# Order of the work in a Householder tridiagonalisation step on four engines

## The edit

The diagonal of the step (Db) is written after the new column and the scale, where it stood before the column. The reflector is written once by VectorE, and ScalarE writes a copy of it times -2 in place of the second copy; the columns D_COL and GAP_COL change places, and the factors of the gap and of mcol change with them, so that mcol becomes a subtraction. GpSimd waits for the new column before its second update of A. TensorE waits for the doubled reflector ahead of the dot products.

```diff
--- before.py
+++ after.py
@@ -55,7 +55,7 @@
      BN_SHIFTED, Z_SQUARED, Z_INV_NORM, LOW_END, BELOW, CHOSEN, LAMBDA, SMALLEST, MINUS_LAMBDA,
      FIRST_SIGN, FIRST_HEAVIER, HEAVIER_SIGN, SIGN, COLUMNS) = range(23)
     (HALF_SIGN, INV_S, SIGNED_HALF_S, INV_ROOT, ROOT, INV_U1, INV_NORM, V_COL, V_GUARDED, SHARE, GAP, CHANGE) = range(12)
-    GAP_COL, D_COL, U_BESIDE, U_HAT, U_AGAIN, COLUMN_A, A_COLUMN, UNIT, ZERO = range(9)
+    D_COL, GAP_COL, U_BESIDE, U_HAT, U_TWICE, COLUMN_A, A_COLUMN, UNIT, ZERO = range(9)
 
     ctx = ExitStack()
     with ctx:
@@ -253,6 +253,7 @@
         inv_u1_ready = sem("inv_u1_ready")
         guarded = sem("guarded")
         beside_ready = sem("beside_ready")
+        twice_ready = sem("twice_ready")
         scale_ready = sem("scale_ready")
         root_ready = sem("root_ready")
         v_ready = sem("v_ready")
@@ -442,7 +443,7 @@
                 if k:
                     dve.wait_ge(dve_steps, mark['second', k - 1])
                     dve.wait_ge(beside_ready, k)
-                step(ttr(scratch[0:n, 0:4], refl[0:n, GAP_COL:U_HAT + 1, n - 1], dots, change))
+                step(ttr(scratch[0:n, 0:4], refl[0:n, D_COL:U_HAT + 1, n - 1], dots, change))
                 changed = here()
                 dve.wait_ge(dve_steps, signed)
                 step(dve.tensor_tensor(signed_half_s, s_, sign, op=ALU.mult))
@@ -462,23 +463,22 @@
                 dve.reciprocal(reflect_cols[0:n, INV_U1:INV_NORM + 1], u1_norm[0:n, k, :]).then_inc(inv_u1_ready, 1)
 
                 dve.wait_ge(inv_u1_ready, k + 1)
-                dve.tensor_tensor(refl[0:r, U_HAT:U_AGAIN + 1, r - 1], am.broadcast_to([r, 2]), inv_u1[0:r].broadcast_to([r, 2]),
-                                  op=ALU.mult).then_inc(u_ready, 1)
+                dve.tensor_tensor(refl[0:r, U_HAT, r - 1:r], am, inv_u1[0:r], op=ALU.mult).then_inc(u_ready, 1)
                 dve.wait_ge(proj_done, k + 1)
                 step(stt(share, inv_norm, proj[:, 0:1], proj[:, 1:2], ALU.mult, ALU.add))
                 shared = here()
-                dve.wait_ge(inv_s_ready, k + 1)
-                step(stt(Db[0:n, k + 1:k + 2], inv_s, proj[:, 0:1], root, ALU.mult, ALU.mult))
-                measured = here()
                 dve.wait_ge(guarded, k + 1)
                 dve.wait_ge(u_ready, k + 1)
                 dve.wait_ge(dve_steps, shared)
                 stt(refl[0:r, COLUMN_A, r - 1:r], refl[0:r, U_HAT, r - 1:r], share[0:r], guard[0:r], ALU.mult, ALU.add).then_inc(a_ready, 1)
                 dve.tensor_tensor(scale_back[0:n, k + 1:k + 2], inv_norm, root, op=ALU.mult).then_inc(scale_ready, 1)
+                dve.wait_ge(inv_s_ready, k + 1)
+                step(stt(Db[0:n, k + 1:k + 2], inv_s, proj[:, 0:1], root, ALU.mult, ALU.mult))
+                measured = here()
 
                 dve.wait_ge(old_diagonal_done, k + 1)
                 dve.wait_ge(dve_steps, measured)
-                step(dve.tensor_scalar(gap_[0:r], Db[0:r, k + 1:k + 2], old_diagonal, -1.0, ALU.add, ALU.mult))
+                step(dve.tensor_scalar(gap_[0:r], Db[0:r, k + 1:k + 2], old_diagonal, 0.5, ALU.add, ALU.mult))
                 halved = here()
                 dve.wait_ge(a_ready, k + 2)
                 dve.wait_ge(scale_ready, k + 1)
@@ -945,8 +945,8 @@
                 n = N - 1 - k
                 if k:
                     pool.wait_ge(dve_steps, mark['second', k - 1])
-                    pool.tensor_scalar(mcol[0:n, :], refl[0:n, GAP_COL, n - 1:n], -0.5, refl[0:n, D_COL, n - 1:n],
-                                       ALU.mult, ALU.subtract).then_inc(nm_ready, 1)
+                    pool.tensor_tensor(out=mcol[0:n, :], in0=refl[0:n, GAP_COL, n - 1:n], in1=refl[0:n, D_COL, n - 1:n],
+                                       op=ALU.subtract).then_inc(nm_ready, 1)
                     pool.wait_ge(urow_outer_ready, k)
                     pool.tensor_tensor(out=A1[0:n, 0:n], in0=A[0:n, 0:n], in1=urow_outer[0:n, 0:n], op=ALU.subtract).then_inc(A1_ready, 1)
                     pool.wait_ge(mrow_outer_ready, k)
@@ -954,6 +954,8 @@
                     if k < STEPS:
                         pool.tensor_tensor(out=refl[0:n, A_COLUMN, n - 2:n - 1], in0=mrow_outer[0:n, n - 1:n], in1=A1[0:n, n - 1:n],
                                            op=ALU.subtract).then_inc(acol_ready, 1)
+                    if k < STEPS:
+                        pool.wait_ge(a_ready, k + 2)
                     pool.tensor_tensor(out=A[0:n, 0:n], in0=A1[0:n, 0:n], in1=mrow_outer[0:n, 0:n], op=ALU.subtract).then_inc(A_ready, 1)
                     pool.wait_ge(A_ready, k + 1)
             power(column_of(BN_INV_STD), column_of(BN_VAR_EPS), 1, 2, powed)
@@ -1041,6 +1043,7 @@
                 act.activation(reflect_cols[0:r, V_GUARDED:V_GUARDED + 1], reflect_cols[0:r, V_COL:V_COL + 1], ACT.Identity,
                                scale=-1.0, bias=deltaI[0:r, r - 1:r]).then_inc(guarded, 1)
                 act.wait_ge(u_ready, k + 1)
+                act.activation(refl[0:r, U_TWICE, r - 1:r], refl[0:r, U_HAT, r - 1:r], ACT.Copy, scale=-2.0).then_inc(twice_ready, 1)
                 act.wait_ge(scale_ready, k + 1)
                 act.activation(refl[0:r, U_BESIDE, r - 1:r], refl[0:r, U_HAT, r - 1:r], ACT.Copy,
                                scale=scale_back[0:r, k + 1:k + 2]).then_inc(beside_ready, 1)
@@ -1219,6 +1222,7 @@
                 if k:
                     te.wait_ge(acol_ready, k)
                     te.wait_ge(u_ready, k)
+                    te.wait_ge(twice_ready, k)
                 mm(bank[1][0:n, 0:6], refl[0:n, COLUMN_A, n - 1:n].broadcast_to([n, n]), refl[0:n, U_HAT:ZERO + 1, n - 1]).then_inc(dots_done, 1)
                 if k:
                     te.wait_ge(A_ready, k)

```

## The computation

```python
Ln = dinv[:, None] * Lap * dinv[None, :]          # 120 x 120
_, U = jnp.linalg.eigh(Ln)                        # the kernel: tridiagonalise, count, twisted factorisation
agg = jnp.einsum('vn,bvd->bnd', U, features)
h = jax.nn.relu(agg @ W1 + b1)
out = h @ W2 + b2
...                                               # attention over the features, batch norm
return jnp.einsum('nv,bvd->bnd', U, z) + z
```

## Baseline

| what | value |
|---|---|
| median of 3 runs | 645.88 us |
| the profiled execution: time, and span of its slowest core | 645.03 us, 643.3 us |
| spans of the 8 cores | 640.2 to 643.3 us |
| busy share of the span: PE, DVE, ACT, POOL | 65%, 87%, 50%, 35% |
| first and last scale_back of the reflector steps | 17.8 us, 304.5 us |
| chain that ended last, by engine | DVE 42%, PE 27%, POOL 13%, issue 9%, ACT 7% |
| POOL TENSOR_SCALAR mcol<-refl (L948) | 118 times, mean 284 ns |
| POOL TENSOR_TENSOR A<-A,mrow_outer (L957) | 118 times, mean 307 ns |

### One profiled run, no edit

One profiled execution on the slowest core, in us unless ns is written; L12 is line 12 of the kernel. 1 busy time (PEld: TensorE's weight loads), 2 busy tenths in 40 slices (PEclk: granted clock), 3 DMA queues, 4 the chain that ended last, 5 costly groups with the idle time before them and its releaser, 6 DMA issues.

```text
span 643.3 us, 11505 instructions; the slowest of 8 cores (640.2 to 643.3 us)
## 1 busy us (share of the span) xinstructions
PE 415.3 (65%) x2336; PEld 323.3 (50%) x2336; DVE 557.2 (87%) x3566; ACT 323.5 (50%) x1060; POOL 227.2 (35%) x713
## 2 busy tenths in 40 slices
PE   1888877776666554443278581760136999999993
PEld 1666655555444332221167571640034788888861
DVE  2888899999999999999898999999964889999982
ACT  0455454555555555554387571130003677778873
POOL 6444444444444444333334320000001144444443
PEclk9999999999999999999995576555556999999996
DMA  6900000000000000000000000000000001110112
GB/s 92 220 6 1 2 2 1 2 2 2 1 3 1 2 1 2 2 1 2 1 1 2 2 1 0 2 1 1 0 1 1 1 1 32 32 25 23 31 48 61
DMA packets 7110, 9.74 MB, mean 15 GB/s; under 512 B 2317, under 2 KB 2949, under 8 KB 7039
## 3 DMA queue, kind: packets, MB, share of 16 engines
q1 hardware_dynamic: 7039, 9.01, 6.2%
HBM read 5.07 MB, written 3.93 MB: 14 GB/s over the span
## 4 chain that ended last, share of the span: by engine, by line
DVE 42%; PE 27%; POOL 13%; issue 9%; ACT 7%; POOLq 0%; ACTq 0%; DVEq 0%
DVE inv_pivots L555 7%; DVE Qt L559 5%; PE bank L1194 5%; PE bank L1233 5%; POOL A L951 4%; ACT urow_outer L1024 4%; PE bank L1199 4%; DVE refl L383 4%; PE bank L1200 3%; PE bank L1201 3%; POOL mcol L948 3%; POOL refl L955 2%; DVE piv L640 2%; DVE reflect_cols L383 2%; DVE inv_piv L636 2%
## 5 line engine op out<-in xcount | busy, mean ns | idle before, releaser
L1045 ACT ACTIVATE refl<-refl,scale_back 118x1 f32<-118x1 f32 (+58 forms) x118 | 34.7, 294 | 86.1 <-DVE scale_back L477 86.1
L1211 PE MATMUL bank<-ident,mcol 118*118 118x118 f32 (+58 forms) x118 | 38.6, 327 | 47.6 <-POOL mcol L948 46.1
L1233 PE MATMUL bank<-ident,refl 119*119 119x119 f32 (+58 forms) x118 | 38.9, 330 | 46.2 <-POOL refl L955 45.9
L948 POOL TENSOR_SCALAR mcol<-refl 118x1 f32<-118x1 f32 (+58 forms) x118 | 33.6, 284 | 94.5 <-DVE reflect_cols L440 52.8
L555 DVE RECIPROCAL inv_pivots<-Qt 120x14 f32<-120x14 f32 x354 | 60.7, 213 | 0.3
L951 POOL TENSOR_TENSOR A<-A,urow_outer 118x118 f32<-118x118 f32 (+58 forms) x118 | 36.0, 305 | 57.1 <-ACT urow_outer L1024 57.1
L559 DVE TENSOR_TENSOR Qt<-Dl,inv_pivots 120x14 f32<-120x14 f32 x354 | 49.0, 174 | 0.0
L1194 PE MATMUL bank<-refl,reflect_cols 119*119 119x2 f32 (+58 forms) x236 | 42.8, 250 | 7.0 <-DVE reflect_cols L383 2.2
L1024 ACT ACTIVATE urow_outer<-bank,mcol 118x118 f32<-118x118 f32 (+58 forms) x118 | 36.1, 306 | 21.2 <-POOL mcol L948 19.0
L1211 PEld LDWEIGHTS bank<-ident,mcol 118*118 118x118 f32 (+58 forms) x118 | 17.5, 148 | 57.7 <-POOL mcol L948 57.0
L1233 PEld LDWEIGHTS bank<-ident,refl 119*119 119x119 f32 (+58 forms) x118 | 17.7, 150 | 56.3 <-POOL refl L955 56.2
(11 more groups left out here) (421 smaller groups left out, 1519.1 us busy)
## 6 DMA issues: line engine op xcount, KB each, us to landing
x_all<-in_x_dram SPq DMA_DIRECT2D x4, 960.0 KB, 17.8
out_dram<-o SPq DMA_DIRECT2D x16, 240.0 KB, 2.4
w_s<-in_L_gnn_W_dram SPq DMA_DIRECT2D x2, 256.0 KB
b_s<-in_L_gnn_b_dram SPq DMA_DIRECT2D x1, 240.0 KB
wo_s<-in_L_gnn_wo_w_dram SPq DMA_DIRECT2D x1, 60.0 KB
gwb<-in_L_gnn_g_w_dram SPq DMA_DIRECT2D x1, 60.0 KB
phb<-in_L_gnn_ph_w_dram SPq DMA_DIRECT2D x1, 60.0 KB
thb<-in_L_gnn_th_w_dram SPq DMA_DIRECT2D x1, 60.0 KB
```

What stands on the lines that cost most here:

```text
L948: pool.tensor_scalar(mcol[0:n, :], refl[0:n, GAP_COL, n - 1:n], -0.5, refl[0:n, D_COL, n - 1:n], ALU.mult, ALU.subtract).then_inc(nm_ready, 1)
L1045: act.activation(refl[0:r, U_BESIDE, r - 1:r], refl[0:r, U_HAT, r - 1:r], ACT.Copy, scale=scale_back[0:r, k + 1:k + 2]).then_inc(beside_re ...
L1211: te.transpose(bank[7][0:n, 0:n], mcol[0:n, :].broadcast_to([n, n]), ident[0:n, 0:n]).then_inc(mrow_done, 1)
L1233: te.transpose(bank[3][0:n, 0:n], refl[0:n, A_COLUMN, n - 2:n - 1].broadcast_to([n, n]), ident[0:n, 0:n]).then_inc(old_diagonal_done, 1)
```

## Expected

The prediction took two nearly equal loops, VectorE with TensorE and GpSimd with ScalarE, to bind the reflector steps. Minus 6.5 us at larger orders, plus 2.5 at small ones and 0.7 for collisions gave about minus 3.3: 642.6 us, range 637 to 650.

## Measured

The edit cost 1.8% of the run time.

The changed kernel takes 657.38 us (median of 4 runs), the kernel before 645.75 us beside it: a ratio of 1.0179, 95% interval 1.0159 to 1.0199, 11.6 us slower.

What follows compares the result with a forecast made beforehand.

Steps and rivals of the forecast that it cites:

- Which loops bind: In the 118 reflector steps: two loops of short dependent work, VectorE with TensorE and GpSimd with ScalarE, end nearly together.
- Directly behind share the column should start after about 0.24 us, 0.11 earlier: VectorE, order 68: without the diagonal between, the new column starts 0.24 us after share instead of 0.35 us.
- The gap after 0.45 us: VectorE: gap 0.45 us behind the column, nothing lost at order 68; at order 24 0.17 us lost, 0.10 won.
- The forecast's sum: Reflector steps: about 73 larger orders minus 6.5 us, about 40 small ones plus 2.5, collisions 0.7; net about minus 3.3 us.
- mcol's instruction: GpSimd's loop: the 284 ns instruction becomes a plain one-column subtraction like the 0.19 us one, 0.09 us less.
- The strongest way to the other side: Held update stretches the moved diagonal; gap some 0.2 us later in most steps, about 653 us; slower overall given 0.27.
- ScalarE's doubled reflector and the held update: Reflector steps: the doubled reflector should land before the column; the held update has slack before its product is used.

## Afterwards

### Why the prediction was wrong

The forecast was 642.6 us; the kernel took 657.4 us. The main cause: the instruction for the diagonal was moved out of time that VectorE could not use (between share, the scalar that the new column reads, and that column) and put in front of the gap instruction, which waits for it. That alone costs 20 us (666.1 against 645.4 us with it moved alone in the kernel before; 657.4 against 637.5 us with it moved back alone in the kernel after); the other parts of the change give 8 to 9 us of it back. (The order of a step is the size of the matrix that is left, 119 in the first of the 118 steps and 2 in the last.)

- **Which loops bind.** The prediction saw two loops that end nearly together: one through VectorE and TensorE's dot products to the next reciprocal, one through GpSimd, ScalarE and the transpose that delivers the old diagonal. The second did bind before: GpSimd's first update stands on the chain that ended last in 76 of 118 steps. After, neither does in most steps. At order 68 the dot products end at 153.50 us and the reciprocal that reads them starts at 153.70 us, because it stands behind the gap and two more instructions in VectorE's own order. This third path, share to column to diagonal to gap to the next reciprocal, takes 0.35 + 0.53 + 0.33 us at order 68, and the same within 0.02 us in the medians of all groups of orders. The sum had no term for it; it asked only whether the gap came later than before.
- **"Directly behind share the column should start after about 0.24 us, 0.11 earlier" failed.** This was the first wrong term. The 0.24 us was read off share's duration of 0.22 us as if the column waited for share alone. With nothing between them the column still starts 0.35 us after share. With the waits for the reflector and the guarded column put ahead of share the distance became 0.25 us, but share came later and the kernel took 661.6 us (one run). So the diagonal had cost the column nothing in most steps. Only where GpSimd's update stretched the diagonal (0.42 us at order 106, 0.22 us after), mostly at the orders of 95 and more, did the column gain 0.10 us (0.45 to 0.35 us), and over all steps that was 2.8 us.
- **"The gap after 0.45 us" failed.** It came 0.53 us behind the column: the diagonal came after 0.21 us as forecast, but from it to the gap that reads it took 0.32 us, not the 0.24 us assumed. With the forecast's numbers share to gap would be 0.69 us; it is 0.88 us. That is 0.19 us a step, or 22 us over 118 steps, more than the 15 us by which the forecast was off: in the large orders the next reciprocal had been held back by other things before, so a part of it had slack (gap to reciprocal 0.53 us before, 0.33 us after, at the orders 95 to 116). At the orders 55 to 74, where the forecast said 0.09 us won, 0.09 us was lost (2.434 to 2.525 us a step). At the orders 3 to 19 the loss is 0.25 us a step (2.219 to 2.469 us), where 0.08 us had been allowed. (The forecast's sum prices 73 and 40 steps, which is 113 of the 118; by its own terms the other five are worth under 0.5 us.)
- **mcol's instruction** was sized right, 284 to 186 ns, but in most steps the loop that it is on no longer binds. With the diagonal back in its old place, mcol, the doubled reflector and the held update together make the kernel 7.9 us faster than before, 637.5 us. There the shorter mcol shows: from its start to the pick of the column after next takes 1.20 us in place of 1.29 us at the orders 75 to 94, and the steps take 2.486 in place of 2.585 us; at the orders 3 to 19, where VectorE set the pace before, they take 2.21 in place of 2.22 us. How much each part gives was not tried apart.
- **The strongest way to the other side** (the held update stretches the moved diagonal, about 653 us) had the right direction and nearly the right time, by another mechanism, so that its nearness is luck. The update starts 0.09 us after the diagonal at order 106, and the diagonal takes 0.22 us. The gap came later because its input was produced later.
- **ScalarE's doubled reflector and the held update** did no harm that shows in the time, since the whole loss goes with the diagonal. But the held update did not have the slack that was forecast: at order 25 TensorE's product with A waits for it. That wait is on no step of the chain that ended last. And the forecast gave the hold no gain, where it has one: it keeps the update off the column. Before, at order 68, the column started 0.01 us behind the update and took 0.32 us; held, 0.21 us. With the diagonal moved and no hold, it took 0.40 us at order 106; from that kernel (666.1 us) to the changed one (657.4 us), column to diagonal shrank by 8.7 us in sum, so that there the gain is the hold's.

The update at order 68 in the kernel before, with the column starting at 152.74 us:

```profile
152.73 0.32 POOL L957 TENSOR_TENSOR A<-A,mrow_outer 68x68 f32<-68x68 f32 x1
```

and the product with A that waits for the update, in the kernel after at order 25:

```profile
260.16 0.15 PEld L1197 LDWEIGHTS bank<-refl,A 24*24 24x24 f32 x2 [0.17 <-POOL A L959]
```

The Trainium skill, page "SBUF — State Buffer", section "SBUF: two separate sides", says that a VectorE instruction with two SBUF inputs and a GpSimd instruction that reads SBUF take the same pair of ports by turns, each for its whole length. This case's traces agree: the diagonal of 0.42 us at order 106 before, and the column of 0.40 us, each started up to 0.03 us behind an update of 0.41 us and ended within 0.02 us of its end.

The Trainium skill, page "VectorE: DVE Perf Modes", section "The DRAIN you can't avoid", says of eight chained copies that semaphores between them cost nothing extra. With these one-column instructions it differs: ones that wait for nothing new start 0.07 to 0.14 us apart, the gap that waits for the diagonal starts 0.32 us behind it. The measurement decides here.

### What to carry to other kernels

Before an instruction is taken out from between a producer and its consumer, look at what the consumer waits for: if the distance is the same without it, it was free there. Where it goes, count the distance to its own first reader, and take that distance from a pair in the trace with the same waits, not from the producer's duration. Then follow what stands behind that reader on the same engine: it moves too. When two loops bind within a few hundredths of a microsecond, a gain counts only if both get shorter.

### What the runs showed of the hardware

- One-column VectorE instructions start 0.07 to 0.14 us apart when nothing new is waited for (diagonal 0.07 us behind the scale, scale 0.14 us behind the column). The column starts 0.25 us behind share when share is the one wait between them, and 0.35 us when the waits for the reflector and the guarded column stand there too. Two further waits there that had been met long before changed nothing (0.35 us). The gap starts 0.32 us behind the diagonal, with a second wait, for the transpose, in front; at order 25 the transpose had ended 0.10 us before the diagonal started (259.69 and 259.79 us), so that only the diagonal was open, and it was 0.32 us all the same. What makes it longer than 0.25 us stays open.
- ScalarE's copy of one column took 0.20 us with a constant scale (the doubled reflector) and 0.29 us with a scale read from a column, in the same steps.
- Some 15 of the 118 steps, at the same orders in several of the kernels, take roughly 0.1 to 0.35 us longer than their neighbours; in the kernel after that is about 4 us in all. With two more waits a step there are 9, and 2.0 us in all, which is about what that kernel won. Their cause is open; a difference of 2 us between such kernels should not be put down to the change made.
